# A stack of four graph layers on one core: three transposes are moved from TensorE to VectorE by way of scratch or block loads, rows are scaled on ScalarE, and each engine gets its own order of steps

## The chip, the cores and the metric

The kernel runs on one core of a Trainium2 chip, in one launch. The metric is the device time of a run in microseconds; the median of three runs stands for the kernel. A profile is one execution of the program recorded by the hardware profiler, and all durations below come from such a record.

## The reference

There are 128 graphs of 128 nodes with 256 features (`x`, fp32) and a 128x128 integer adjacency per graph (`adj`, nearly all entries 0 or 1). Four layers run one after the other; each is added to its input and the sum is normalised over the features (mean and variance per row).

```
x = layernorm(x + gat4(x, adj))            # layer 0: 4-head attention over neighbours, elu
x = layernorm(x + gru3(x, adj))            # layer 1: three rounds: aggr = A^T (h W_l); h = GRU(aggr, h)
x = layernorm(x + rel(x, adj) + bias)      # layer 2: one masked sum per relation id 1..4, each times a weight
x = layernorm(x + gat1(x, adj))            # layer 3: 1-head attention over neighbours, elu
```

Below, x1, x2 and x3 are the normalised results of layers 0, 1 and 2. As relation ids above 1 hardly occur, the kernel looks once through the adjacency for one (`scan`, `flag`) and skips the other three relations by a branch when there is none.

## The kernel before

Graphs go through in **units** of two (64 units) for the two attention layers ("pre" is layer 0, "post" layer 3) and the relation layer, and in **halves** of up to four graphs (33 halves, the first and last with two) for the GRU. Half k holds units 2k-1 and 2k. A GRU half of three rounds and two column chunks is a run of 216 matmuls of 512 columns in the split-precision form high*high + high*low + low*high: each fp32 operand is stored as a rounded part (`xt_h`, `ht_h`, `ag_h`) and a remainder (`xt_l`, `ht_l`, `ag_l`).

The order of all the work is written out by hand as text: `FIRST` for the start, `HALF` for one half in the steady stretch, with indices relative to the half t, and `LAST` for the end. A word such as `att_xt(post,-2,0)` is a step; `program_order` turns the text into one list, and `walk` lets each engine go through that list and issue, in order, its own share of every step. All engines so far see the same order. Each engine runs its instructions strictly in order; a step's wait holds up everything behind it on that engine. `SLOTS`, `TAKES` and `take` say which buffer a step takes and what must be over before it is used again. The PSUM banks 0 to 3 (`light`) serve all steps but the GRU gates, which have banks 4 to 7.

The steps that the change speaks of:

- `att_xt` (TensorE line 811, ScalarE 1057, VectorE 1292 and 1297) makes the transposed input of an attention layer, which its projection `att_wh` needs as stationary operand. For layer 3, TensorE turns the four 128x128 pieces of x3 into PSUM, ScalarE copies the rounded part and VectorE the remainder. For layer 0 from unit 6 on (`blocked`), `x_blocks` (SyncE, line 678) loads x as 32x32 blocks in turned block order by eight DMAs of 32 KB, and VectorE turns each block within itself (line 1292).
- `gru_turn0` (TensorE 913, ScalarE 1136, VectorE 1422 and 1424) does the same for x1, the GRU's first state: eight TensorE transposes per half. `gru_hn(k,0,0)`, the first gate matmul of a half that uses it, waits for it; `gru_agg(k,0,c)` reads x1 unturned.
- `rel_adjt` (GpSimd 1498, TensorE 861, ScalarE 1117) turns the adjacency of a unit by two TensorE transposes, after GpSimd has made it fp32. `rel_mask` (GpSimd) makes the mask for `rel_h1`.
- `att_res` adds the residual and takes mean and variance on VectorE; GpSimd makes the reciprocal deviation (`one_over_deviation`, lines 1506, 1508); `att_norm` scales the rows on VectorE (line 1363) into x1 or `out_t`. For layers 1 and 2 (`gru_norm`, `rel_norm`) ScalarE scales the rows (line 1176) with a shift made by VectorE (line 1358) and GpSimd (line 1512).
- `att_pv(post)` ends with VectorE dividing the PSUM result by the softmax sum (line 1346); ScalarE then takes the exponential for elu (line 1111).
- `att_store` is the DMA of `out_t`, issued by ScalarE (line 1191).

## Time and profile before

| what | value |
|---|---|
| median of 3 runs | 2617.6 us (2617.41 to 2618.63) |
| the profiled execution, first to last instruction (span) | 2616.2 us |
| TensorE matmul busy | 2564.6 us, 98% of the span |
| VectorE, ScalarE, GpSimd busy | 79%, 62%, 42% |
| mean granted TensorE clock | 0.992 |
| DMA | 128.99 MB, mean 49 GB/s |

The page gives no time of the profiled execution other than its span; 1.4 us lie between the span and the median of the runs. Busy means that instructions of that engine were under way. A matmul's recorded duration overlaps the next one's, since matmuls are pipelined: what a matmul costs TensorE is read from the distance between two starts.

### The profile page before, as it was taken

The numbers are of one execution on the slowest core, as the hardware profiler recorded it, in microseconds if no ns is written. First come the engines' busy times: TensorE is split into PE (matmuls) and PEld (weight loads), VectorE is DVE, ScalarE is ACT, GpSimd is POOL, SyncE is SP. The second block draws the span as 40 slices with busy tenths as digits, with TensorE's granted clock in tenths as the row PEclk, the third lists the DMA queues.
The fourth block names the chain that finished last, engine by engine and source line by source line (L and its number), as shares of the span: only waits on it lengthen the run. The fifth ranks groups of instructions, "written<-read, shape, count | busy, mean of one in ns | idle before, by whom it ended". The sixth has DMA issues, their size and how long they took to land.

```text
span 2616.2 us, 48544 instructions
## 1 busy us (share of the span) xinstructions
PE 2564.6 (98%) x14979; PEld 2219.6 (85%) x14979; DVE 2064.6 (79%) x5210; ACT 1629.9 (62%) x4153; POOL 1093.8 (42%) x1264
## 2 busy tenths in 40 slices
PE   7999999999999999999999999999999999999995
PEld 6888888888888888888888888888888888888884
DVE  7877887877887877887877887877887877887765
ACT  5556665666665666665666665666665666665553
POOL 1333444443444443444443444443444443444342
PEclk9999999999999999999999999999999999999997
DMA  5212121112121212111212121212121212121000
GB/s 166 78 39 54 33 52 46 52 50 58 32 53 44 54 50 58 32 53 43 54 50 58 31 54 42 55 50 58 31 54 42 55 49 58 31 55 38 27 13 21
DMA packets 265105, 128.99 MB, mean 49 GB/s; under 512 B 139760, under 2 KB 249840, under 8 KB 264816
## 3 DMA queue, kind: packets, MB, share of 16 engines
q1 hardware_dynamic: 245120, 107.97, 15.8%
q10 hardware_dynamic: 19696, 17.44, 2.0%
q8 instruction: 147, 2.41, 0.4%
q14 instruction: 142, 1.16, 0.1%
HBM read 108.27 MB, written 17.08 MB: 48 GB/s over the span
## 4 chain that ended last, share of the span: by engine, by line
PE 94%; DVE 1%; issue 1%; ACT 0%; POOL 0%; POOLq 0%; DVEq 0%; ACTq 0%
PE psum L938 60%; PE psum L792 10%; PE psum L926 6%; PE psum L853 6%; PE psum L975 3%; PE psum L842 3%; PE psum L869 2%; PE psum L811 1%; PE psum L913 1%; PE psum L861 1%; DVE stats L1351 0%; ACT x L1176 0%; POOL rstd L1508 0%; DVE first_scores L1322 0%; DVE moments L1355 0%
## 5 line engine op out<-in xcount | busy, mean ns | idle before, releaser
L938 PE MATMUL psum<-ag_h,wc_h 128*128 128x512 f32 (+1 forms) x1188 | 489.0, 412 | 2.7 <-issue 2.0
L938 PE MATMUL psum<-ht_h,whh_h 128*128 128x512 f32 (+1 forms) x1188 | 483.0, 407 | 0.7 <-ACT g_z L1159 0.6
L938 PE MATMUL psum<-ht_h,whh_l 128*128 128x512 f32 (+1 forms) x1188 | 462.8, 390 | 0.0
L938 PE MATMUL psum<-ag_l,wc_h 128*128 128x512 f32 (+1 forms) x1188 | 461.9, 389 | 0.0
L938 PE MATMUL psum<-ht_l,whh_h 128*128 128x512 f32 (+1 forms) x1188 | 461.7, 389 | 0.0
L938 PE MATMUL psum<-ag_h,wc_l 128*128 128x512 f32 (+1 forms) x1188 | 461.5, 388 | 0.0
L1506 POOL TENSOR_SCALAR rstd<-moments 128x2 f32<-128x2 f32 x256 | 73.3, 286 | 858.6 <-DVE moments L1355 854.1
L1557 POOL TENSOR_TENSOR ht<-ht,g_n 128x512 f32<-128x512 f32 (+1 forms) x198 | 251.7, 1271 | 71.3 <-ACT g_n L1164 63.7
L938 PEld LDWEIGHTS psum<-ht_h,whh_l 128*128 128x128 f32 x1188 | 224.9, 189 | 50.8
L938 PEld LDWEIGHTS psum<-ag_h,wc_l 128*128 128x128 f32 x1188 | 223.4, 188 | 50.5
L938 PEld LDWEIGHTS psum<-ht_l,whh_h 128*128 128x128 f32 x1188 | 225.7, 190 | 40.0
L938 PEld LDWEIGHTS psum<-ag_h,wc_h 128*128 128x128 f32 x1188 | 223.6, 188 | 42.3 <-issue 2.2
L938 PEld LDWEIGHTS psum<-ht_h,whh_h 128*128 128x128 f32 x1188 | 224.9, 189 | 40.2 <-ACT g_z L1159 0.8
L938 PEld LDWEIGHTS psum<-ag_l,wc_h 128*128 128x128 f32 x1188 | 224.7, 189 | 38.8
L1155 ACT ACTIVATE g_r<-psum,bias_rz 128x512 f32<-128x512 f32 (+1 forms) x198 | 132.8, 671 | 156.8 <-PE psum L938 155.9
L1095 ACT ACTIVATE first_scores<-first_scores,first_low 128x128 f32<-128x128 f32 x512 | 198.7, 391 | 50.9 <-DVE first_low L1322 50.7
L1552 POOL TENSOR_TENSOR ht_l<-ht,ht_h 128x1024 fp32r<-128x1024 f32 (+1 forms) x66 | 155.7, 2360 | 176.5 <-DVE ht_h L1455 176.4
L1159 ACT ACTIVATE g_z<-psum,bias_rz 128x512 f32<-128x512 f32 (+1 forms) x198 | 133.2, 673 | 147.0 <-PE psum L938 144.0
L1351 DVE BATCH_NORM_STATS2 stats<-y_t 128x6 f32<-128x256 f32 x512 | 192.2, 417 | 8.9 <-issue 1.4
L1508 POOL TENSOR_TENSOR rstd<-rstd,mhalf 128x2 f32<-128x2 f32 x256 | 186.7, 729 | 21.3
L1065 ACT ACTIVATE wh<-psum 128x264 f32<-128x264 f32 (+1 forms) x256 | 99.7, 390 | 122.1 <-PE psum L792 116.2
L792 PE MATMUL psum<-w_h,xt_h 128*128 128x258 f32 (+1 forms) x512 | 155.6, 304 | 7.6 <-DVE xt_l L1297 7.6
(152 smaller groups left out, 6218.3 us busy)
## 6 DMA issues: line engine op xcount, KB each, us to landing
first_scores<-first_kept SPq DMA_DIRECT2D x116, 256.0 KB, 3.7
adj_i<-in_adj_dram SPq DMA_DIRECT2D x128, 128.0 KB, 3.2
x_in<-in_x_dram SPq DMA_DIRECT2D x64, 256.0 KB, 3.8
out_dram<-out_t ACTq DMA_DIRECT2D x64, 256.0 KB, 2.5
x_blocks<-in_x_dram SPq DMA_DIRECT2D x464, 32.0 KB, 2.1
part<-in_adj_dram SPq DMA_DIRECT2D x32, 256.0 KB, 3.3
adj_g<-in_adj_dram SPq DMA_DIRECT2D x31, 256.0 KB, 3.3
last_scores<-last_kept SPq DMA_DIRECT2D x59, 128.0 KB, 3.0
```

What stands on the lines that cost most here:

```text
L792: last = mm(dst, s, m, start=(k == 0), stop=(k == n - 1))
L853: last = mm(LIGHT[:, i, at:at + L.f], L.turned[pi][:, h if kind == "pre" else q, :], wh[w][:, q, h * L.f:(h + 1) * L.f], start=True, stop= ...
L926: last = mm(LIGHT[:, i, q * P:(q + 1) * P], rows[:, q, c * P:(c + 1) * P], edges[k % 2][:, q, :], start=True, stop=True)
L938: last = mm(dst, s, m, start=(first and k == 0), stop=(last_part and k == len(flat) - 1))
L1065: f(wh[w][:, q, 0:L.cols], LIGHT[:, i, 0:L.cols], ACT.Copy).then_inc(L.wh_ready, 1)
L1095: f(L.scores[ti][:, at, :], L.scores[ti][:, at, :], ACT.Exp, bias=L.low[ti][:, at:at + 1], scale=-1.0, accum_out=L.sum[:, q, h:h + 1]).the ...
L1155: f(g_r[:, nodes_of(k)], R_PS[:, nodes_of(k)], ACT.Tanh, bias=bias_rz[:, c:c + 1], scale=0.5).then_inc(s_r, 1)
L1159: f(g_z[c][:, nodes_of(k)], Z_PS[:, nodes_of(k)], ACT.Tanh, bias=bias_rz[:, 2 + c:3 + c], scale=0.5).then_inc(s_z, 1)
L1351: nc.vector.bn_stats(stats[yi][:, q, :], y_t[yi][:, q, :]).then_inc(s_stats[yi], 1)
L1508: tt(rstd[yi][:], rstd[yi][:], mhalf[:], ALU.pow).then_inc(s_rstd[yi], 1)
L1552: tt(ht_l[k % 2][:, :, nodes_of(k)], ht[k % 2][:, :, nodes_of(k)], ht_h[k % 2][:, :, nodes_of(k)].bitcast(F32), ALU.subtract).then_inc(s_h ...
L1557: tt(ht[k % 2][:, c, nodes_of(k)], ht[k % 2][:, c, nodes_of(k)], g_n[:, nodes_of(k)], ALU.subtract).then_inc(s_d, 1)
```

## The change

- **x1** is no longer turned on TensorE from unit 5 on. `x1_keep` (ScalarE issues the DMA) writes the normalised unit to a DRAM scratch; `x1_blocks` (SyncE) loads it back as blocks by four DMAs of 64 KB; `x1_turn` turns the blocks on VectorE into `ht` and then rounds them on ScalarE into `ht_h`; `x1_low` makes the remainder on VectorE. It replaces `gru_turn0`.
- **x3** goes the same way for layer 3 up to unit 58: `x3_keep`, `x3_blocks`, and `att_xt` on VectorE. The remainder is a step of its own, `att_low`.
- **The adjacency** is loaded a second time as blocks (`post_load`, four DMAs) and turned on VectorE as integers (`rel_adjt`); GpSimd's conversion, TensorE's transposes and ScalarE's copy go.
- `x_blocks` issues four DMAs of 64 KB in place of eight of 32 KB, and the ring `xs` has four buffers for all three uses.
- `att_norm` moves to ScalarE, and the shift of all four norms is made on GpSimd in two instructions; VectorE's part goes.
- `att_exp(post)` reads PSUM and multiplies by the reciprocal sum on ScalarE, once for the exponential and once for `hn`, in two instructions each; VectorE's product goes.
- A step may name an engine (`dve.gru_in(0,0,0)`): that engine's share then stands at this place, and the others' where the plain word stands. `HALF` is written anew; in `FIRST` and `LAST` little moves (`att_exp(post)` earlier).
- The weights of the relations above 1 are loaded by SyncE inside its own branch, not at the start.

```
...
          "pre_pen": 1, "rows": 2, "pre_t": 2, "pre_pt": 2, "pre_hn": 1, "pre_y": 1,
-         "post_pen": 2, "post_t": 1, "post_pt": 1, "post_hn": 1, "post_y": 1, "x2s": 1, "h1": 1, "mt": 1, "adjt": 2, "x3": 2, "xs": 2,
-         "adjg": 1, "nodes": 1, "agg": 1, "prep": 4, "scan": 3, "adjf": 1, "out": 1, "yr": 1, "yf": 1, "x1": 3}
+         "post_pen": 2, "post_t": 1, "post_pt": 1, "post_hn": 1, "post_y": 1, "x2s": 1, "h1": 1, "mt": 1, "adjt": 2, "x3": 2, "xs": 4,
+         "adjg": 1, "nodes": 1, "agg": 1, "prep": 4, "scan": 3, "adjb": 1, "out": 1, "yr": 1, "yf": 1, "x1": 3}
 TAKES = {
...
-    return kind == "pre" and u >= BLOCKED
+    return u >= BLOCKED if kind == "pre" else u < POST_BLOCKED
...
-att_pv(post,-3,1)
-gru_z(-1,1,1)  att_exp(post,-3,1)
-gru_in(-1,1,1)
-gru_agg(0,0,0)
-gru_agg(0,0,1)  att_spread(pre,1,0,0)  att_spread(pre,1,0,1)  att_store(post,-3,0)  rel_norm(-2,0)  att_res(post,-3,1)
-        att_scores(pre,1,0,0)  att_scores(pre,1,0,1)  pre_load(1,1)
+att_exp(post,-3,1)  x1_low(0,1)  dve.gru_z(-1,1,1)  dve.att_res(post,-3,1)  dve.gru_in(-1,1,1)
+gru_z(-1,1,1)
+gru_in(-1,1,1)  att_spread(pre,1,0,0)  dve.gru_agg(0,0,0)
+gru_agg(0,0,0)  rel_bias(-2,1)  rel_norm(-2,0)  x3_keep(-2,0)
+gru_agg(0,0,1)  att_res(post,-3,1)  att_scores(pre,1,0,0)  att_spread(pre,1,0,1)  x3_blocks(-2,0)
+        act.att_scores(pre,1,0,1)  gru_n(-1,1,1)  pre_load(1,1)  att_scores(pre,1,0,1)  act.gru_hn(0,0,0)
...
+gru_z(0,0,0)  rel_adjt(-2,1)  rel_mask(-2,1)  att_xt(post,-2,0)
+gru_in(0,0,0)  att_low(post,-2,0)  dve.gru_in(0,0,0)  gru_new(-1,1,1)  gru_split(-1,1)
...
+gru_rzh(0,1,0)  gru_fin(-1,0)  rel_mask(-1,0)  rel_bias(-1,0)
+gru_r(0,1,0)  att_norm(pre,1,1)
+gru_z(0,1,0)  x1_keep(1,1)  dve.gru_z(0,1,0)  x1_turn(1,0)  rel_adjt(-1,0)  att_spread(post,-2,1,0)
+gru_in(0,1,0)  dve.x1_turn(1,0)  dve.gru_in(0,1,0)  x1_low(1,0)  att_scores(post,-2,1,0)  post_load(-1,1)
+        gru_fin(-1,1)  gru_norm(-1,0)
+gru_hn(0,1,1)  att_norm(post,-2,0)  att_prob(post,-2,1)  act.gru_hn(0,1,1)  gru_n(0,1,0)  x1_blocks(1,1)
+        att_xt(pre,2,0)  att_low(pre,2,0)  dve.x1_turn(1,1)  pool.rel_rest(-1,0)  att_store(post,-2,0)  x_blocks(2,1)
+gru_rzh(0,1,1)  rel_h1(-1,0)
+gru_r(0,1,1)  x1_turn(1,1)  gru_new(0,1,0)  att_pt(post,-2,1,0)  att_rows(pre,2,0)  pe.gru_z(0,1,1)  act.x1_turn(1,1)
+        att_wh(pre,2,0,0)  att_wh(pre,2,0,1)  gru_norm(-1,1)  rel_y1(-1,0)  att_pv(post,-2,1)  rel_rest(-1,0)
 """
 
...
+X1_BLOCKED = 5
+POST_BLOCKED = 59
...
+    moved = {(e, s) for e, s in placed_order if e}
+
+    def order_of(engine):
+
+        return [s for e, s in placed_order if e == engine or not e and (engine, s) not in moved]
...
+            def post_load(u):
+                load_adj("post_load", u)
+                take(sp, "adjb", "post_load", u)
+                blocks = adj[2 * u:2 * u + 2].rearrange("g (b i) (f j) -> f i (g b) j", i=TURN, j=TURN)
+                for f in range(P // TURN):
+                    sp.dma_start(adj_b[f * TURN:(f + 1) * TURN].rearrange("i (m j) -> i m j", j=TURN), blocks[f]).then_inc(s_adjb, 16)
...
+            def load_blocks(i, blocks):
+                for f in range(P // TURN):
+                    sp.dma_start(xs[i][f * TURN:(f + 1) * TURN].rearrange("i c (m j) -> i c m j", j=TURN),
+                                 blocks[f].rearrange("i c g b j -> i c (g b) j")).then_inc(s_xs[i], 16)
...
+            def x1_blocks(u):
+                i = take(sp, "xs", "x1_blocks", u)
+                sp.wait_ge(s_x1_kept[u % 2], 16 * ((u - X1_BLOCKED) // 2 + 1))
+                load_blocks(i, x1_kept[u % 2].rearrange("g (b i) (c f j) -> f i c g b j", i=TURN, f=P // TURN, j=TURN))
...
-            def rel_adjt(u):
-                i = take(pe, "light", "rel_adjt", u)
-                pe.wait_ge(s_adjf, u + 1)
-                for q in range(2):
-                    last = turn(LIGHT[:, i, q * P:(q + 1) * P], adj_f[:, q, :], ident[:])
-                last.then_inc(s_adjt_ps, 1)
...
+                if kind == "pre":
+                    act.wait_ge(L.hn_ready, u + 1)
+                    f(y_t[Y_OF[kind]][:].rearrange("p q d -> p (q d)"), L.hn[:], ACT.Exp).then_inc(L.ex_ready, 1)
+                    return
+                i = slot("light", "att_pv", kind, u)
+                act.wait_ge(L.pv_psum, u + 1)
+                act.wait_ge(L.inv_ready, u + 1)
+                for q in range(2):
+                    last = f(y_t[Y_OF[kind]][:, q, :], LIGHT[:, i, q * D:(q + 1) * D], ACT.Exp, scale=L.inv[:, q, 0:1])
+                last.then_inc(L.ex_ready, 1)
+                take(act, kind + "_hn", "att_pv", kind, u)
+                for q in range(2):
+                    last = f(L.hn[:, q * D:(q + 1) * D], LIGHT[:, i, q * D:(q + 1) * D], ACT.Copy, scale=L.inv[:, q, 0:1])
+                last.then_inc(L.hn_ready, 1)
...
+            def x1_turn(u):
+                k = half_of(u)
+                act.wait_ge(s_ht0, u + 2)
+                f(ht_h[k % 2][:, :, unit_columns(u)], ht[k % 2][:, :, unit_columns(u)], ACT.Copy).then_inc(s_ht0_h, 1)
...
+            def att_norm(kind, u):
+                if kind == "pre":
+                    k, at = half_of(u), 2 * place_of(u)
+                    if u == units(k)[0]:
+                        take(act, "x1", "att_norm", kind, u)
+                    scale_rows(Y_OF[kind], u, x1[k % 3][:, at:at + 2, :], s_x1)
+                else:
+                    take(act, "out", "att_norm", kind, u)
+                    scale_rows(Y_OF[kind], u, out_t, s_outn)
...
+            def x3_keep(u):
+                act.wait_ge(s_x3, u + 1)
+                after(act, LAY["post"].xt_high, u - 1)
+                act.dma_start(x3_kept[u % 2].rearrange("g n d -> n g d"), x3[slot("x3", "rel_norm", u)][:]).then_inc(s_x3_kept[u % 2], 16)
+
+            def x1_keep(u):
+                act.wait_ge(s_x1, u + 1)
+                if u - 2 >= X1_BLOCKED:
+                    act.wait_ge(s_ht0, u)
+                at = 2 * place_of(u)
+                act.dma_start(x1_kept[u % 2].rearrange("g n d -> n g d"), x1[half_of(u) % 3][:, at:at + 2, :]).then_inc(s_x1_kept[u % 2], 16)
...
-                if yi >= 2:
-                    dve.wait_ge(s_mom[yi], uses * 2 + 2)
-                    ts(shift[yi][:], moments[yi][:, :, 0], -1.0, None, ALU.mult).then_inc(s_minus[yi], 1)
-
-            def normalise(yi, uses, dst, semaphore):
-                dve.wait_ge(s_rstd[yi], uses + 1)
-                for q in range(2):
-                    last = ts(dst[:, q, :], y_t[yi][:, q, :], moments[yi][:, q, 0:1], rstd[yi][:, q:q + 1], ALU.subtract, ALU.mult)
-                last.then_inc(semaphore, 1)
...
+            def rel_adjt(u):
+                ai = take(dve, "adjt", "rel_adjt", u)
+                dve.wait_ge(s_adjb, 64 * (u + 1))
+                nc.vector.transpose(adj_t[ai][:], adj_b[:]).then_inc(s_adjt, 1)
...
+            def x1_turn(u):
+                k = half_of(u)
+                i, rounds = ring("xs", "x1_blocks", u)
+                dve.wait_ge(s_fin_ps, 2 * k - 3)
+                dve.wait_ge(s_xs[i], 64 * (rounds + 1))
+                stand(dve)
+                nc.vector.transpose(ht[k % 2][:, :, unit_columns(u)], xs[i][:]).then_inc(s_ht0, 1)
+
+            def x1_low(u):
+                k = half_of(u)
+                dve.wait_ge(s_ht0_h, u + 2)
+                tt(ht_l[k % 2][:, :, unit_columns(u)], ht[k % 2][:, :, unit_columns(u)],
+                   ht_h[k % 2][:, :, unit_columns(u)].bitcast(F32), ALU.subtract).then_inc(s_ht0_l, 1)
...
-                if yi >= 2:
-                    pool.wait_ge(s_rstd[yi], uses + 1)
-                    pool.wait_ge(s_minus[yi], uses + 1)
-                    tt(shift[yi][:], shift[yi][:], rstd[yi][:], ALU.mult).then_inc(s_shift[yi], 1)
+                pool.wait_ge(s_rstd[yi], uses + 1)
+                for q in range(2):
+                    last = ts(shift[yi][:, q:q + 1], moments[yi][:, q, 0:1], -1.0, rstd[yi][:, q:q + 1], ALU.mult, ALU.mult)
+                last.then_inc(s_shift[yi], 1)
...
```

## Rows read from the trace of the kernel before

**Rows 1.** The page: busy time by engine, and shares of the chain that ended last.

```profile
PE 2564.6 (98%) x14979; PEld 2219.6 (85%) x14979; DVE 2064.6 (79%) x5210; ACT 1629.9 (62%) x4153; POOL 1093.8 (42%) x1264
...
PE 94%; DVE 1%; issue 1%; ACT 0%; POOL 0%; POOLq 0%; DVEq 0%; ACTq 0%
```

**Rows 2.** Windows: length, busy us (instructions) by engine, clock, DMA share, GB/s.

```profile
1300.00:1378.51 78.51, 78.51 (x457) 67.91 (x456) 63.16 (x161) 50.36 (x128) 34.21 (x39) 1.00 0.18 48
...
1348.00:1350.00 2.00, 2.00 (x14) 1.74 (x13) 1.94 (x9) 0.69 (x1) 0.00 (x0) 1.00 0.90 211
...
2540.00:2560.00 20.00, 14.88 (x104) 13.62 (x104) 10.74 (x29) 9.07 (x23) 9.96 (x13) 0.91 0.04 14
```

**Rows 3.** Timeline of TensorE, 1327 to 1330 us: start, duration, line, operands.

```profile
1327.07 0.39 PE L938 MATMUL psum<-ht_h,whh_l 128*128 128x512 f32 x1
1327.31 0.60 PE L811 MATMUL psum<-ident,x 128*128 128x128 f32 x4
1327.66 0.48 PE L938 MATMUL psum<-ag_h,wc_h 128*128 128x512 f32 x1
1327.98 0.40 PE L938 MATMUL psum<-ag_l,wc_h 128*128 128x512 f32 x1
1328.21 0.39 PE L938 MATMUL psum<-ag_h,wc_l 128*128 128x512 f32 x1
...
1328.90 0.39 PE L938 MATMUL psum<-ag_h,wc_l 128*128 128x512 f32 x1
1329.14 0.38 PE L861 MATMUL psum<-ident,adj_f 128*128 128x128 f32 x2
1329.27 0.48 PE L938 MATMUL psum<-ag_h,wc_h 128*128 128x512 f32 x1
1329.59 0.40 PE L938 MATMUL psum<-ag_l,wc_h 128*128 128x512 f32 x1
```

**Rows 4.** Groups of TensorE instructions: count, busy us, mean ns, idle before.

```profile
L811 PE MATMUL psum<-ident,x 128*128 128x128 f32 x256 | 39.7, 279 | 2.8 <-ACT x L1176 2.8
L913 PE MATMUL psum<-ident,x 128*128 128x128 f32 x256 | 38.5, 273 | 0.5 <-DVE x L1363 0.5
...
L861 PE MATMUL psum<-ident,adj_f 128*128 128x128 f32 x128 | 24.6, 274 | 3.4 <-POOL adj_f L1498 3.4
```

**Rows 5.** Groups of VectorE instructions, columns as in the rows above.

```profile
L1422 DVE CAST ht_h<-ht 128x512 fp32r<-128x512 f32 (+1 forms) x66 | 54.2, 821 | 9.2 <-ACT ht L1136 9.2
L1363 DVE TENSOR_SCALAR x<-y_t,moments,rstd 128x256 f32<-128x256 f32 x128 | 51.1, 440 | 1.9 <-POOL rstd L1508 1.9
...
L1346 DVE TENSOR_TENSOR last_hn<-psum,last_inv 128x512 f32<-128x512 f32 x64 | 44.2, 691 | 13.5 <-PE psum L853 4.3 <-DVE last_inv L1341 1.0
...
L1292 DVE STREAM_TRANSPOSE xt_f<-x_blocks 128x512 f32<-128x512 f32 x58 | 39.8, 686 | 0.0
...
L1306 DVE STREAM_TRANSPOSE score_rows<-wh 128x64 f32<-128x64 f32 x117 | 28.1, 240 | 3.7 <-ACT wh L1065 0.8
```

**Rows 6.** Groups of ScalarE and GpSimd instructions, same columns.

```profile
L1176 ACT ACTIVATE x<-y_t,shift,rstd 128x256 f32<-128x256 f32 x256 | 139.0, 595 | 8.4 <-POOL shift L1512 8.4
...
L1111 ACT ACTIVATE y_t<-last_hn 128x512 f32<-128x512 f32 x64 | 40.2, 628 | 61.3 <-DVE last_hn L1346 61.3
...
L1057 ACT ACTIVATE xt_h<-xt_f 128x512 fp32r<-128x512 f32 x58 | 36.6, 632 | 91.9 <-DVE xt_f L1292 91.9
...
L1512 POOL TENSOR_TENSOR shift<-shift,rstd 128x2 f32<-128x2 f32 x128 | 32.2, 252 | 10.0
...
L1105 ACT ACTIVATE last_turned<-psum 128x256 f32<-128x256 f32 x64 | 23.9, 373 | 2.2 <-PE psum L842 2.2
```

**Rows 7.** DMA issues of the page: count, size each, median us from issue to landing.

```profile
out_dram<-out_t ACTq DMA_DIRECT2D x64, 256.0 KB, 2.5
x_blocks<-in_x_dram SPq DMA_DIRECT2D x464, 32.0 KB, 2.1
```

**Rows 8.** Timeline of SyncE's queue: one burst of block loads.

```profile
1300.86 3.92 SPq L678 DMA_DIRECT2D x_blocks<-in_x_dram  x8
```

**Rows 9.** ScalarE's issue of the stores, by line: duration ns min/median/max, first and last.

```profile
L1191 ACTq DMA_DIRECT2D out_dram<-out_t x64: 378/378/444, 251.2 to 2613.6; - x64
```

More of the change, by code:

```diff
@@ new lines @@
+gru_r(0,0,1)  att_spread(pre,1,1,0)
+gru_z(0,0,1)
+gru_in(0,0,1)  att_prob(post,-2,0)  x3_blocks(-2,1)  dve.att_res(pre,1,0)  att_res(pre,1,0)  rel_norm(-2,1)
+        pool.gru_n(0,0,1)  x3_keep(-2,1)
+gru_agg(-1,2,0)  gru_n(0,0,1)
+gru_agg(-1,2,1)  att_pt(post,-2,0,0)  att_scores(pre,1,1,0)
+gru_hn(-1,2,0)
+gru_rzh(-1,2,0)  gru_new(0,0,1)  gru_split(0,0)  att_exp(post,-2,0)  att_pv(post,-2,0)  att_xt(post,-2,1)
+        att_low(post,-2,1)  att_scores(pre,1,1,1)
+gru_r(-1,2,0)  att_spread(pre,1,1,1)
@@ L210 @@
 gru_r(-1,0,0)  gru_n(-2,1,1)
-gru_z(-1,0,0)  att_xt(post,-5)
+gru_z(-1,0,0)  att_xt(post,-5)  att_low(post,-5)
 gru_in(-1,0,0)
@@ L275, in steps_of @@
         name, args = word[:-1].split("(")
-        steps.append((name,) + tuple(a if a in ("pre", "post") else int(a) for a in args.split(",") if a))
+        engine, _, name = name.rpartition(".")
+        steps.append((engine, (name,) + tuple(a if a in ("pre", "post") else int(a) for a in args.split(",") if a)))
     return steps
@@ L289, in placed @@
     u = 2 * k - 1 + a[1]
-    if name == "x_blocks" and not blocked("pre", u):
+    if name == "x_blocks" and not blocked("pre", u) or name in ("x3_keep", "x3_blocks") and not blocked("post", u):
+        return []
+    if name in ("x1_keep", "x1_blocks", "x1_turn", "x1_low") and u < X1_BLOCKED:
         return []
@@ L300, in from_end @@
         return (name,) + a[:at] + (a[at] + (halves if name.startswith("gru") else 2 * halves - 2),) + a[at + 1:]
[L302 removed]
+    first, last = [s for _, s in steps_of(FIRST)], [from_end(s) for _, s in steps_of(LAST)]
     apart = set(first) | set(last)
[L304 removed]
+    middle = [(e, s) for t in range(-2, halves + 3) for e, step in steps_of(HALF) for s in placed(step, t, halves)]
     scans = [("scan", i) for i in range(SCANS) if ("scan", i) not in apart]
     out = []
[L307 to L309 removed]
+    for e, s in middle:
+        if (e, s) == ("", ("rel_rest", 0)) and ("flag",) not in apart:
+            out += [("", ("flag",)), ("", ("learn",))]
         if s[0] in ("att_rows", "att_spread", "att_scores") and ("att_direct",) + s[1:3] + (0,) in apart:
@@ L312, in program_order @@
         if s not in apart:
-            out.append(s)
-            if s[0] in ("gru_hn", "gru_rzh", "gru_r", "gru_z") and scans:
-                out.append(scans.pop(0))
+            out.append((e, s))
+            if not e and s[0] in ("gru_hn", "gru_rzh", "gru_r", "gru_z") and scans:
+                out.append(("", scans.pop(0)))
     assert not scans
-    return first + out + last
+    return [("", s) for s in first] + out + [("", s) for s in last]
 def bass_gnn_stack(nc, x, adj, L0_gnn_W, L0_gnn_a_src, L0_gnn_a_dst, L1_gnn_weight, L1_gnn_w_ih,
```

281 lines of the change are left out of this document (131 added, 150 removed).

## The prediction

> **What bounds the kernel now.** I read four views in this order. First the page: TensorE has matmuls under way for 98% of the span and carries 94% of the chain that ended last [rows 1]. The reader is to see that no other engine has more than 1% of that chain. Second the windows, because a share over the whole span mixes start, steady stretch and end: one half of the GRU with its share of units is a period of 78.51 us in the middle, and TensorE is busy for 78.51 of it at full clock [rows 2]. VectorE has 63.16 us of it (80%), ScalarE 50.36 (64%), GpSimd 34.21 (44%). Near the end this is over: from 2540 to 2560 TensorE has 14.88 of 20 us, so there a chain through several engines sets the time. Third the timeline of TensorE, because "busy" is drawn from overlapping records: the starts of neighbouring 512-column matmuls lie 0.23 to 0.24 us apart without a hole [rows 3], so the stretch is really full and an instruction taken from TensorE there shortens it by its whole distance. Fourth the groups of the three kinds of transposes that go [rows 4], for their counts.
>
> **What leaves TensorE.** The price of a transpose is read from starts. Around four x3 transposes, the gate matmul before them starts at 1327.07 and the second one after them at 1327.98: 0.91 us for two gate distances and four transposes. Two distances are 2 x 0.235 = 0.47 (1327.98 to 1328.21 is 0.23, and 0.24 occurs as well), so four cost 0.44 us, 0.11 each [rows 3]. The two adjacency transposes: 1328.90 to 1329.59 is 0.69, less 0.47 is 0.22, again 0.11 each. This includes the slower first gate matmul behind such a group, so it does not matter how the groups are cut. The mean of 273 to 279 ns of one [rows 4] is not the price: it holds the overlap.
>
> Counts: the adjacency loses all 128. x3 has 256, four per unit; units 0 to 58 go: 236. x1 has 256; units 5 to 63 go: 236. That is 600 transposes, 600 x 0.11 = 66.0 us, or 2.2 us in each of about 30 halves; a period becomes 78.5 - 2.2 = 76.3 us, if nothing else takes TensorE's place.
>
> **What VectorE gets and loses**, per half. Added: two turns of x1 and two of x3 at 0.686 us, the row of the same instruction on x, and two adjacency turns of 256 columns, which no row shows: between 0.240 (64 columns) and 0.686 (512) [rows 5], on a straight line 0.43. Sum 2.74 + 0.86 = 3.6 us. Taken away: eight row scalings of 0.44 (3.5), two products for `hn` of 0.69 (1.4), two casts of 0.82 (1.6): 6.5 us. Remainder steps stay (`x1_low` for line 1424). Net 63.2 - 2.9 = 60.3 of 76.3 us, 79%: its load is as it was. VectorE turns only 32x32 blocks, so the DMA has to put blocks in turned order; x already goes that way [rows 5, 7].
>
> The Trainium skill, in "VectorE: DVE Perf Modes", The three transpose paths and the rules behind it, advises TensorE for a full 128x128 transpose where PSUM will do as the destination. The rows agree that TensorE is cheaper by instruction (0.44 us for four against 0.686), and by that alone the change would be a loss of 0.25 us for each four; but here the 0.44 are on the engine that is full.
>
> **What ScalarE gets**, per half: eight scalings at 0.595 (the row of the same operation for x2 and x3) = 4.8; two casts of x1 at 0.632 = 1.3; for each of two units four instructions of 128x256 from PSUM in place of one exponential of 0.628: the nearest rows are 0.373 (same size and source, no scale) and 0.595 (with scale and bias, from SBUF), so 1.7 to 3.5 for both, I take 2.6 [rows 6]; four more DMA issues at 0.378 [rows 9] = 1.5. Sum 10.2, without what it is rid of (copies of x1 and the adjacency). 50.4 + 10.2 = 60.6 of 76.3 us, 79%. VectorE stands at 80% now while TensorE has no hole, so a load of that size can be hidden; if it were not, its cover is gone and each microsecond late at a step that TensorE waits for costs 30 us over the kernel.
>
> **GpSimd**: 16 small instructions for the shift in place of four of 0.252 [rows 6]; at that price + 3.0 us, to 37 of 76.3. Ahead of each normalised row lies about 0.5 us more (two of them behind the power). **SyncE**: 32 block issues per half in place of 16. One takes 3.92 / 8 = 0.49 us now [rows 8]; with twice the bytes each between 0.49 and 0.98, so + 7.8 to + 23.5 us of its queue, which has room. **DMA**: the share is 0.18 over a period and up to 0.90 for two microseconds in a burst of one unit's blocks [rows 2]. Per half there will be five more such bursts (two x1, two x3, two half-sized for the adjacency) and four stores: about 5 x 2.2 / 76 = 0.14 and a little for the stores, to about 0.35 to 0.4. It does not bind. The larger `xs` ring, the weights of the skipped relations, and split `att_low` cost nothing on TensorE; the remainder still ends before the same projection.
>
> **The longer way of x1.** This is the place where a gain can be given back. From the shift being ready to the remainder: two scalings 1.19, the store 2.5 from issue to landing, four issues 1.96, landing of the last at 2.1 [rows 6 to 8], turn 0.69, cast 0.63, remainder 0.69: 9.8 us. In the new text the second unit's scaling stands behind ScalarE's share of `gru_r(0,1,0)`, and `gru_hn(0,0,0)` of the next half needs the result. Between them TensorE has 48 gate matmuls (48 x 0.235 = 11.3 us) and some 60 smaller ones of 0.11 to 0.12 (about 6.6): 18 us against 9.8 and perhaps 2 for gate activations in between. Six microseconds are spare. A narrower place is on VectorE's queue: `dve.x1_turn(1,1)` stands ahead of its share of `rel_h1(-1,0)`, on which `rel_y1` on TensorE waits. Up to that, TensorE has 42 gate matmuls and 26 small ones: 9.9 + 3.0 = 12.9 us; the way up to the turn is 8.4, with 0.7 for the remainder and about 2 for the gates 11.1. Some 2 us are spare. For x3 (`x3_keep` in `gru_agg(0,0,0)`, projection in `gru_hn(0,0,1)`) the count is similarly narrow. So I cost the stalls at nothing, with an upper bound below.
>
> **Start and end.** `FIRST` keeps its TensorE transposes but for the adjacency. At the end TensorE is not full [rows 2], so about ten adjacency transposes there give nothing: 1.1 us of the 66. Each scaling in the closing chain takes 2 x (0.595 - 0.440) = 0.3 more and up to 0.5 for the shift: 0.8 for the last store; the four relation norms ahead of it have 0.25 more each. Together 1.8, I take 2; bounds 0 and 5.
>
> **The sum.** 2616.2 - 66.0 + 1.1 + 2.0 = 2553.3 us of span; the runs lie 1.4 above the profiled span, so 2554.7, say 2555 us.
>
> **The rivals.**
>
> *Part of it is given back* (2585 us). At one of the narrow places the data come some 1 us after their slack in each of 30 halves: + 30 us. For it: in-order queues, four steps newly on ScalarE, a DMA write and a read in each of two chains. Against it: 2 us or more spare by the count above.
>
> *The scratch comes late* (slower, 2645 us). The blocks of x1 or x3 hold up VectorE's queue at the turn. With 2 us spare, the point at which it decides is 4.2 us late (2 + 2.2: the gain is gone); at 5 us late it costs 30 x 3 = 90 us: 2645. For it: all blocks are pieces of 32 elements, SyncE may take 2 us longer for each set of four, the store must land before the load is issued, and bursts at 0.90 share queue behind each other [rows 2]. Against it: eight issues of the same pieces land 2.1 us after the issue now [rows 7]. The Trainium skill, in "DMA: Bandwidth & Descriptors", Specifications, states that pieces below 512 bytes do not run at line rate, and in its account of one DMA that the wait for the write to land is most of the fixed 2 us; the trace's 2.5 us for a store agrees, and by its 2.1 us for a load of such pieces the low rate is not what a set of blocks waits for.
>
> *The transposes were hidden anyway* (2617 us, no change): then the starts in the timeline would show holes at the groups; they don't [rows 3], and little speaks for it, but a give-back of just 2.2 us per half would look the same.
>
> **How the numbers follow.** No lasting stall: 0.63, with 2546 to 2566 of its own (0.125 us per transpose at the low end; 5 us at the end and 0.2 us per half at the high one). Part given back: 0.22, 2566 to 2605. No change: 0.04. Scratch late: 0.11. The range of 2545 to 2592 leaves out the scratch, no change, and the worst part of the second case. About 0.2% (5 us) can be told from no change: faster 0.85, same 0.04, slower 0.11.
>
> **What would show it.** Right: a period of about 76.3 us with TensorE full in it; lines for x1, x3 and adjacency transposes gone but for 20 + 20; VectorE and ScalarE near 79%. Wrong: idle time of TensorE in the middle, put down to VectorE's remainder (`xt_l`, `h_l` or `ht_l`), with VectorE's turn waiting for a DMA; or ScalarE's gates late behind a scaling. A period of 76.3 with a longer end would say that the end was mis-sized; a period below 75.9, that a transpose costs TensorE more than 0.13.

## The result, and the profile after

The changed kernel takes 2609.15 us (median of six runs, 2608.08 to 2611.09) against 2617.51 us for the kernel before beside it: a ratio of 0.9964, 95% interval 0.9952 to 0.9975. It is faster, as forecast, but by 8.4 us and not by 62. That is outside the range of 2545 to 2592. The profiled execution has a span of 2607.8 us.

The page of the changed kernel: busy time by engine, the two groups of the row scaling, and the DMA issues through the scratch.

```profile
PE 2514.1 (96%) x14379; PEld 2158.4 (83%) x14379; DVE 1962.8 (75%) x4883; ACT 1779.6 (68%) x4536; POOL 1240.7 (48%) x1584
...
L1237 ACT ACTIVATE x<-y_t,shift,rstd 128x256 f32<-128x256 f32 x384 | 208.6, 593 | 57.4 <-POOL shift L1597 57.1
...
L1597 POOL TENSOR_SCALAR shift<-moments,rstd 128x1 f32<-128x1 f32 x512 | 193.3, 390 | 26.7
...
x_kept<-x ACTq DMA_DIRECT2D x118, 256.0 KB, 2.2
x_blocks<-x_kept SPq DMA_DIRECT2D x472, 64.0 KB, 2.4
```

600 matmuls fewer and 50.5 us of TensorE's busy time less than in [rows 1]: the transposes are gone. But TensorE is no longer full. The windows of the changed kernel, one period in the middle and the stretch near the end (columns as in [rows 2]):

```profile
1300.00:1377.87 77.87, 76.87 (x438) 65.90 (x437) 60.13 (x151) 54.97 (x141) 38.88 (x50) 1.00 0.34 79
2540.00:2560.00 20.00, 16.67 (x119) 16.46 (x120) 10.29 (x29) 10.68 (x25) 6.18 (x11) 0.83 0.08 20
```

The period is 77.87 here instead of 78.51, and TensorE stands still for 1.00 us of it. In the kernel before, the waits view of TensorE from 300 to 2400 us is empty. In the changed kernel it has three lines: the line waited for, us in total, times, longest.

```profile
PE psum L850 <- DVE xt_l L1384: 20.2, 28, 0.9
PE psum L900 <- ACT first_scores L1145: 8.8, 27, 0.9
PE psum L988 <- DVE ag_l L1519: 0.9, 3, 0.3
```

27 or 28 times in 27 halves means once in each half, and both belong to one place: `att_pt(pre,1,0,1)` waits for ScalarE's `att_prob`, and right after it `att_wh(post,-2,0,0)`, the projection of x3, waits for x3's remainder (`xt_l`). The waits view counts from the modelled end of the last matmul; by distances of starts, as in [rows 3], the stops of these 27 halves come to 39.7 us.

Where the 8.4 us come from, between the first aggregation of half 4 (300.36 us before, 301.19 after) and that of half 31 (2420.53 and 2407.46): start 0.8 us longer; 27 periods of 78.525 and 78.010, 13.9 saved; from there to the end 195.67 and 200.34, 4.7 longer (mean granted clock of that end: 0.91 and 0.90).

The timeline of the changed kernel at that place, one half (start us, duration, engine, line, in brackets the idle time before and its releaser):

```profile
1314.40 0.41 DVE L1444 BATCH_NORM_AGGREGATE moments<-stats 128x2 f32<-128x6 f32 x2
1314.60 1.95 PE L976 MATMUL psum<-edges,x 128*128 128x128 f32 x16
...
1315.01 0.46 POOL L1592 TENSOR_SCALAR rstd<-moments 128x2 f32<-128x2 f32 x1 [4.55 <-DVE moments L1444]
1315.55 1.00 POOL L1594 TENSOR_TENSOR rstd<-rstd,mhalf 128x2 f32<-128x2 f32 x1
1316.65 1.03 POOL L1597 TENSOR_SCALAR shift<-moments,rstd 128x1 f32<-128x1 f32 x2
...
1317.78 1.10 ACT L1237 ACTIVATE x<-y_t,shift,rstd 128x256 f32<-128x256 f32 x2 [1.43 <-POOL shift L1597]
1318.91 0.37 ACTq L1263 DMA_DIRECT2D x_kept<-x  x1
1319.32 0.60 ACT L1204 ACTIVATE ag_h<-psum 128x512 fp32r<-128x512 f32 x1 [0.44 <-ACT x L1237]
1319.81 2.44 ACT L1136 ACTIVATE first_scores<-first_scores,wh 128x128 f32<-128x128 f32 x8
...
1321.10 2.59 SPq L709 DMA_DIRECT2D x_blocks<-x_kept  x4
1321.11 0.69 DVE L1403 SCALAR_TENSOR_TENSOR first_scores<-first_scores 128x512 f32<-128x512 f32 x1 [0.47 <-ACT first_scores L1136]
...
1326.00 0.43 DVE L1463 STREAM_TRANSPOSE adj_t<-adj_b 128x256 int32<-128x256 int32 x1
1326.36 0.66 DVE L1378 STREAM_TRANSPOSE xt_f<-x_blocks 128x512 f32<-128x512 f32 x1
...
1327.12 0.63 ACT L1107 ACTIVATE xt_h<-xt_f 128x512 fp32r<-128x512 f32 x1
...
1327.30 0.63 PE L900 MATMUL psum<-ident,first_scores 128*128 128x128 f32 x4 [0.31 <-ACT first_scores L1145]
...
1327.78 0.69 DVE L1384 TENSOR_TENSOR xt_l<-xt_f,xt_h 128x512 fp32r<-128x512 f32 x1 [0.76 <-ACT xt_h L1107]
...
1328.62 0.36 PE L850 MATMUL psum<-w_h,xt_h 128*128 128x258 f32 x1 [0.69 <-DVE xt_l L1384]
```

The half's first aggregation starts at 1314.60. The reader is to see two lines of work that start at GpSimd and end within a microsecond of each other. One is ScalarE's queue: it stands 1.43 us at the scaling of x3 for GpSimd's shift, and the second half of `gru_agg`, the scores and `att_prob` stand behind it. The other is x3's own line: scaling, store (landed 1321.04), four loads (the last landed 1325.51), turn, cast, remainder. VectorE takes up the turn 0.85 us after the blocks have landed, without waiting for a DMA: the score steps, `gru_z` and the adjacency's turn stand ahead of it in VectorE's queue, and the score steps had waited for ScalarE (1321.11). In this half, then, ScalarE's line is the later one and reaches x3's turn by way of VectorE's queue.

### The profile page after: what moved, and what is told of

The parts are those of the page before. It is cut to its first block and busy times, and to the rows that moved or that the text cites. A ratio compares the mean times of both kernels' runs of the same rounds, so it can differ in the third digit from the quotient of the medians.

```text
span 2607.8 us, 48430 instructions
## 1 busy us (share of the span) xinstructions
PE 2514.1 (96%) x14379; PEld 2158.4 (83%) x14379; DVE 1962.8 (75%) x4883; ACT 1779.6 (68%) x4536; POOL 1240.7 (48%) x1584
## 5 line engine op out<-in xcount | busy, mean ns | idle before, releaser
L988 PE MATMUL psum<-ht_h,whh_h 128*128 128x512 f32 (+1 forms) x1188 | 476.9, 401 | 1.4 <-ACT g_z L1220 1.4
L1643 POOL TENSOR_TENSOR ht<-ht,g_n 128x512 f32<-128x512 f32 (+1 forms) x198 | 264.6, 1336 | 252.0 <-ACT g_n L1225 251.8
L1592 POOL TENSOR_SCALAR rstd<-moments 128x2 f32<-128x2 f32 x256 | 66.5, 260 | 664.7 <-DVE moments L1444 657.1
L988 PEld LDWEIGHTS psum<-ht_h,whh_l 128*128 128x128 f32 x1188 | 223.8, 188 | 50.5
L988 PEld LDWEIGHTS psum<-ag_l,wc_h 128*128 128x128 f32 x1188 | 224.4, 189 | 39.7
L1237 ACT ACTIVATE x<-y_t,shift,rstd 128x256 f32<-128x256 f32 x384 | 208.6, 593 | 57.4 <-POOL shift L1597 57.1
L1594 POOL TENSOR_TENSOR rstd<-rstd,mhalf 128x2 f32<-128x2 f32 x256 | 206.4, 806 | 21.3
L1597 POOL TENSOR_SCALAR shift<-moments,rstd 128x1 f32<-128x1 f32 x512 | 193.3, 390 | 26.7
L1525 DVE SCALAR_TENSOR_TENSOR g_hn<-g_r,g_hn 128x512 f32<-128x512 f32 (+1 forms) x198 | 135.7, 685 | 82.4 <-ACT g_r L1216 82.4
```

Source lines behind the costliest of these rows:

```text
L988: last = mm(dst, s, m, start=(first and k == 0), stop=(last_part and k == len(flat) - 1))
L1237: last = f(dst[:, q, :], y_t[yi][:, q, :], ACT.Identity, bias=shift[yi][:, q:q + 1], scale=rstd[yi][:, q:q + 1])
L1525: stt(g_hn[c][:, nodes_of(k)], g_r[:, nodes_of(k)], 1.0, g_hn[c][:, nodes_of(k)], ALU.add, ALU.mult).then_inc(s_t1, 1)
L1592: ts(rstd[yi][:], moments[yi][:, :, 1], EPS, None, ALU.add).then_inc(s_eps[yi], 1)
L1594: tt(rstd[yi][:], rstd[yi][:], mhalf[:], ALU.pow).then_inc(s_rstd[yi], 1)
L1597: last = ts(shift[yi][:, q:q + 1], moments[yi][:, q, 0:1], -1.0, rstd[yi][:, q:q + 1], ALU.mult, ALU.mult)
```

## The experiments

Theories at the start: **Q**, ScalarE's queue stands for GpSimd's shift, and all behind it comes late; **R**, the round trip through the scratch is last (the prediction's slower rival in a small size); **L**, ScalarE simply has too much work in that stretch. e6 adds **N**: the schedule has no room anywhere, so that a stop removed at one place turns up at the next. In the table the period is the mean over the same 27 halves, the waits are those of TensorE from 300 to 2400 us in the waits view.

| run | time us | ratio to before, 95% interval | period us | waits us |
|---|---|---|---|---|
| changed kernel | 2609.2 | 0.9964 [0.9952, 0.9975] | 78.01 | 29.9 |
| e4 adjacency alone | 2604.8 | 0.9958 [0.9942, 0.9975] | 78.11 | 0 |
| e1 shift partly on VectorE | 2607.6 | 0.9967 [0.9954, 0.9979] | 77.90 | 29.3 |
| e2 x3 on TensorE | 2597.8 | 0.9927 [0.9911, 0.9944] | 77.67 | 8.5 |
| e3 blocks of x for x3 | 2608.2 | 0.9967 [0.9956, 0.9979] | 77.99 | 29.2 |
| e5 scaling behind scores | 2623.2 | 1.0017 [1.0008, 1.0027] | 78.57 | 47.9 |
| e6 TensorE's gates first | 2611.6 | 0.9977 [0.9967, 0.9986] | 78.14 | 32.3 |
| e56 both | 2628.0 | 1.0038 [1.0024, 1.0052] | 78.67 | 49.1 |
| e25 e5, x3 on TensorE | 2596.1 | 0.9916 [0.9900, 0.9933] | 77.57 | 5.3 |
| e7 x3 scaled on VectorE | 2712.4 | 1.0358 [1.0340, 1.0377] | 81.88 | 114.7 |
| e8 `gru_agg` ahead of scaling | 2595.7 | 0.9919 [0.9902, 0.9937] | 77.58 | 23.0 |
| e9 store issued by SyncE | 2594.7 | 0.9914 [0.9896, 0.9931] | 77.52 | 22.8 |
| e10 e8 and e9 | 2591.2 | 0.9895 [0.9878, 0.9911] | 77.37 | 22.3 |
| e11 e10, adjacency behind | 2589.4 | 0.9890 [0.9873, 0.9906] | 77.36 | 22.4 |
| e12 e10, gates first | 2575.2 | 0.9836 [0.9820, 0.9852] | 76.82 | 6.0 |
| e13 e10, last five on VectorE | 2585.2 | 0.9876 [0.9859, 0.9892] | 77.37 | 22.4 |
| e14 e12 and e13 | 2572.1 | 0.9829 [0.9816, 0.9843] | 76.87 | 7.0 |
| e15 e12 without e10 | 2593.3 | 0.9911 [0.9895, 0.9926] | 77.46 | 12.1 |

**The price of a transpose (e4).** The kernel before with only the adjacency turned on VectorE.

```
-    turn(LIGHT[:, i, q * P:(q + 1) * P], adj_f[:, q, :], ident[:])     # TensorE, two a unit
+    nc.vector.transpose(adj_t[ai][:], adj_b[:])                        # VectorE, blocks loaded by post_load
```

> The kernel before with the adjacency part alone: loaded again as blocks by four DMAs in post_load, turned on VectorE, mask from integers; order of steps as before. If a transpose costs TensorE 0.11 us and nothing takes its place: 128 x 0.11 = 14 us less 1 us at the end, 2604.5. If other work or waits fill the time: 2617.

The time is the one that was expected for 0.11 us a transpose; its four runs spread from 2602.3 to 2607.5 us. Four transposes a half less gave a period 0.415 us shorter, 0.104 each, and no stop. This one part alone gives as much as the whole change (the two intervals overlap).

**Which line is last (e1, e2, e3).** e1 gives VectorE the negated mean of x3's shift back, so that GpSimd has one instruction there:

```
+    if yi == 2: ts(shift[yi][:], moments[yi][:, :, 0], -1.0, None, ALU.mult)      # VectorE
+    if yi == 2: tt(shift[yi][:], shift[yi][:], rstd[yi][:], ALU.mult); return     # GpSimd
```

> The changed kernel, but the shift of layer 2's norm is made as before (minus the mean on VectorE, one product on GpSimd). Its trace shows TensorE stopping at one place in each half, 1.4 us, at att_wh(post,-2,0,0). Theory Q (queues): ScalarE stands 1.4 us at rel_norm for GpSimd's two shift instructions, and all behind it (ag_h, att_scores, att_prob, the cast of x3) is late; so with a shift that is 0.8 us shorter the stop is 0.8 us shorter, 28 x 0.8 = 22 us, about 2587. Theory R (round trip): the way of x3 through scratch is last; its head is the same shift, so also about 2587. Theory L (ScalarE simply has too much to do in that line): no change, 2609.

The single instruction took 0.74 us in place of 1.03 for the two, ScalarE still stood 1.33 us, and the stops stayed. The time is the one that L asked for, but the shift became 0.3 us shorter and not 0.8: the lever was too short to judge Q.

e2 turns x3 on TensorE again (`POST_BLOCKED = 59` becomes `0`):

> The changed kernel, but x3 is turned on TensorE again (four transposes per unit, no x3_keep, no x3_blocks). 236 transposes at 0.11 us are + 26 us of TensorE. Theory R: the stop of 1.4 us per half goes, 2609 - 40 + 26 = 2595. Theories Q and L: ScalarE's cast of x3 still stands behind att_prob, so most of the stop stays and the transposes come on top: 2625 to 2635.

The stop for `att_prob` went and the one for x3's remainder fell from 20.2 to 8.5 us, which is worth more than the eight transposes a half that came back. The time is what R asked for (2595) and not what Q did (2625 to 2635). Q's number had left out, though, that the issue of the store goes from ScalarE's queue as well, and with it the turn from VectorE's; so e2 does not part the two theories.

e3 loads blocks of x, which need no store, in place of x3's, so that layer 3 works on another input:

```
-    sp.wait_ge(s_x3_kept[u % 2], 16 * (u // 2 + 1))
-    load_blocks(i, x3_kept[u % 2].rearrange(...))
+    load_blocks(i, x[2 * u:2 * u + 2].rearrange(...))
```

> The changed kernel, but x3_blocks loads the blocks of x instead of those of x3 and does not wait for the store (x3_keep still stores), so layer 3 works on another input. The scratch round trip is off the path; all queues keep their instructions. Theory R: the stop goes, about 2570. Theories Q and L: no change, 2607 to 2610.

The waits view of e3, lines as in the changed kernel:

```profile
PE psum L849 <- DVE xt_l L1383: 19.2, 28, 0.7
PE psum L899 <- ACT first_scores L1144: 8.9, 27, 0.9
```

Nothing moved: with the blocks there early, TensorE stops as long as before. So in the changed kernel as it stands the scratch is not what comes last; R is refuted for it.

**Moving ScalarE's and TensorE's order (e5, e6, e56, e25).** e5 puts ScalarE's scaling and store of x3 behind `gru_agg`'s second half and four scores; e6 lets TensorE do 24 gate matmuls ahead of the place; e56 does both; e25 is e5 with x3 on TensorE.

```
e5   gru_agg(0,0,0)  rel_bias(-2,1)  rel_norm(-2,0)
     gru_agg(0,0,1)  att_res(post,-3,1)  att_scores(pre,1,0,0)  act.rel_norm(-2,0)  x3_keep(-2,0)  ...
e6   gru_hn(0,0,1)  pe.gru_rzh(0,0,1)  att_rows(post,-2,0)  att_pt(pre,1,0,0)  ...
```

> Only ScalarE's order is changed: the relational layer's row scaling and the store of x3 stand behind gru_agg's second half and the first four score instructions, so that ScalarE does these while GpSimd still makes the shift. Theory Q (the line behind the row scaling comes late because ScalarE stands 1.4 us there for GpSimd): att_prob starts 1 to 1.4 us earlier, TensorE's wait for it (0.47 us a half) goes, that for x3's remainder (0.86 us a half) falls to 0.4 or less, because the scaling itself starts only some 0.3 us later; period 77.0 or less, time 2580 to 2592. Rival L (ScalarE has too much work in that stretch, whatever its order): within 4 us of 2609.

> Only TensorE's order is changed: the 24 matmuls of gru_rzh(0,0,1), some 2.8 us, stand ahead of att_pt(pre,1,0,0), so that the two places where TensorE stops are reached that much later. Theory Q and theory L alike (the work is late by under 1.5 us at one place, and elsewhere there is room): the stops of that place go, period about 76.5, time 2566 to 2578. Rival N (the schedule has no room anywhere, what is given at one place is taken at the next): stops turn up at a later place, in all 25 us or more over 27 halves, time 2590 or more.

> Both orders of the two runs before. Theory Q: nothing is late by more than the 2.8 us given, so the period is 76.5 and the time 2564 to 2574, no more than 6 us under the run with TensorE's order alone. Rival N (no room anywhere): 2585 or more.

> x3's transposes back on TensorE (8 a half, 0.88 us) together with ScalarE's order of the first run of this call. Theory Q: the 0.48 us a half at which TensorE still stopped with x3 on TensorE goes, period 77.1 to 77.2, time 2580 to 2586. Rival L: as with x3 on TensorE alone, 2597 within 4.

e5 is slower than either of its theories allowed. e6 and e56 went against Q and L and came out as N had it: over its limits of 2590 and 2585 us, with the stops at a later place. In e5 the scores themselves came late: the timeline of e5 shows ScalarE waiting for their rows, and then VectorE waiting for x3's blocks.

```profile
1321.84 1.28 ACT L1136 ACTIVATE first_scores<-first_scores,wh 128x128 f32<-128x128 f32 x4 [0.69 <-DMA first_scores<-first_kept]
1323.02 1.08 ACT L1237 ACTIVATE x<-y_t,shift,rstd 128x256 f32<-128x256 f32 x2
...
1330.85 0.71 DVE L1378 STREAM_TRANSPOSE xt_f<-x_blocks 128x512 f32<-128x512 f32 x1 [1.28 <-DMA x_blocks<-x_kept]
```

The scaling started 4.46 us after the half's first aggregation (1318.56) in place of 3.18 (1317.78 - 1314.60), and the store and loads behind it became last: TensorE's waits for `xt_l` rose from 20.2 to 44.8 us. So x3's own line has less than 1.3 us to spare beside ScalarE's. Theory Q alone falls; theory **Q2** takes its place: both lines end at that place, nearly together. In e6 the stop came out elsewhere on the same queue. The waits view of e6:

```profile
PE psum L1025 <- DVE first_turned L1422: 16.4, 27, 0.6
PE psum L988 <- ACT g_z L1220: 14.4, 27, 1.8
```

The gates that were moved ahead write the sums of z, which ScalarE must have read first, and that reading stands behind `att_prob`. The other line is the turning back of the previous half's state, which waits for VectorE's `first_turned`. So e6 does not say that there is no room, only that these two orders stand in the way; e12 moves both. e25 hardly differs from e2 (2596.1 and 2597.8), against what Q asked for (2580 to 2586).

**The two lines one by one (e7, e8, e9).** e7 scales x3 on VectorE as the kernel before does for `att_norm`, with the store issued by SyncE; e8 puts only `gru_agg`'s second half ahead of ScalarE's scaling; e9 moves only the issue of the store to SyncE.

```
e7   + ts(dst[:, q, :], y_t[2][:, q, :], moments[2][:, q, 0:1], rstd[2][:, q:q + 1], ALU.subtract, ALU.mult)   # VectorE
e8   gru_agg(0,0,1)  act.rel_norm(-2,0)  x3_keep(-2,0)  att_res(post,-3,1)  att_scores(pre,1,0,0)  ...
e9   - act.dma_start(x3_kept[...], x3[...])      + sp.dma_start(x3_kept[...], x3[...])   # ahead of x3_blocks
```

> x3's rows are scaled on VectorE as in the kernel before (two instructions a unit, from mean and rstd, no shift from GpSimd), and SyncE issues the store of x3; all else as in the changed kernel. Theory Q2 (two lines of nearly one length end at that place: ScalarE's line that stands for GpSimd's shift, with the scores, att_prob and the cast behind it; and x3's own line from the scaling over store, loads and turn): both become 1.4 us or more shorter, the two stops (1.33 us a half) go, period 76.4 to 76.7, time 2566 to 2578. Rival V (VectorE, with 1.5 us a half more, or SyncE, with two issues more, becomes the late one): stops of 15 us or more over 27 halves, time 2585 or more.

> Only ScalarE's order: gru_agg's second half (0.60 us), whose sums are in PSUM by then, stands ahead of the row scaling and the store; the scores stay behind. Theory Q2: the scaling starts as before (it waits for the shift), everything behind it some 0.6 us earlier: the stop for att_prob (0.47 us a half) goes, the one for x3's remainder falls from 0.86 to some 0.3; time 2578 to 2592. Rival L (ScalarE's or another engine's total work decides, or x3's line alone): 2600 or more.

> Only the store of x3 is issued by SyncE, right ahead of the loads of its blocks, in place of ScalarE. Theory Q2: ScalarE's line becomes 0.44 us shorter, x3's own line stays: the stop for att_prob goes, that for x3's remainder falls to 0.4 to 0.5; time 2582 to 2594. Rival V (SyncE is the late one): slower than 2609.

e8 and e9 each took 13 to 15 us off, with the same work on ScalarE in e8: L is refuted. Both still ended just above the times that Q2 asked for. The waits views, first of e8, then of e9:

```profile
PE psum L850 <- DVE xt_l L1384: 21.1, 28, 1.4
PE psum L900 <- ACT first_scores L1145: 1.9, 6, 0.7
```

```profile
PE psum L855 <- DVE xt_l L1384: 21.9, 28, 1.4
PE psum L905 <- ACT first_scores L1150: 0.9, 3, 0.6
```

The stop for `att_prob` fell from 8.8 to 1.9 and 0.9 us, as expected; the one for x3's remainder stayed at 21 to 22 us, which was not. e7 missed what Q2 asked for by over 130 us. Its timeline:

```profile
1374.32 1.00 POOL L1598 TENSOR_TENSOR rstd<-rstd,mhalf 128x2 f32<-128x2 f32 x1
1375.29 1.29 POOL L1632 TENSOR_TENSOR x_b<-x,bias_rel 128x512 f32<-128x512 f32 x1
...
1375.39 1.74 DVE L1460 SCALAR_TENSOR_TENSOR y_t<-last_hn,y_t 128x512 f32<-128x512 f32 x1
...
1379.38 0.72 DVE L1447 TENSOR_SCALAR x<-y_t,moments,rstd 128x256 f32<-128x256 f32 x2
```

The deviation is there at 1375.3, but VectorE comes to the scaling at 1379.38, behind the residual, the statistics, `gru_in` and `gru_agg` that stand ahead of it in its queue: x3 is scaled 6.75 us after the half's first aggregation (1373.35) in place of 4.28, though the shift is saved. Rival V held, by the place in the queue and not by VectorE's load. The period is 3.9 us longer than in the changed kernel, and the waits view of e7 shows three stops of TensorE in each half:

```profile
PE psum L855 <- DVE xt_l L1380: 45.5, 27, 3.5
PE psum L993 <- ACT g_r L1221: 35.6, 26, 2.1
PE psum L993 <- DVE ag_l L1523: 33.3, 26, 1.6
```

**Which line ends last then, and is there room elsewhere (e10 to e13).** e10 is e8 and e9 in one; e11 turns the adjacency behind x3's blocks (`dve.rel_adjt(-2,1)` after `att_xt(post,-2,0)`); e12 is e10 with TensorE's gates first, and now ScalarE's cast of x3 stands behind its reading of z and `gru_r(0,0,1)` ahead of `gru_turn(-1,1,0)`; e13 is e10 with x3 of the last five units scaled on VectorE, without the shift.

```
e12  gru_r(0,0,0)  att_prob(pre,1,0)
     gru_hn(0,0,1)  pe.gru_rzh(0,0,1)  att_rows(post,-2,0)  att_pt(pre,1,0,0)  ...
     gru_rzh(0,0,1)  pe.gru_r(0,0,1)  gru_turn(-1,1,0)  att_pv(pre,1,0)  ...
```

> gru_agg's second half first on ScalarE and the store of x3 issued by SyncE, the two edits that each gave some 14 us, in one kernel. Theory Q2, with ScalarE's line the last: the second edit takes another 0.44 us off it, the stop for x3's remainder falls from 0.93 to about 0.5 us a half, time 2578 to 2588. Rival D (x3's own line over the store and the loads is last by now): 2591 to 2597, as each alone.

> As the run before, and VectorE turns the adjacency (0.43 us) behind x3's block and not ahead of it. If VectorE's queue is what x3's turn still waits for: another 8 to 12 us less. If the loads' landing or ScalarE's line is: within 4 us of the run before.

> As the first run of this call, and TensorE does gru_rzh(0,0,1) ahead of att_pt(pre,1,0,0), with ScalarE's reading of z ahead of the cast of x3 and gru_r(0,0,1) ahead of the turning back. Theory Q2 (late by little at one place, room elsewhere): all stops of the half go, period 76.4 to 76.7, time 2564 to 2576. Rival N (no room: the stop comes out at another place): 2580 or more.

> As the first run of this call, with the rows of x3 of the last five units scaled on VectorE, without GpSimd's shift. If the longer end of the changed kernel comes from the shift and ScalarE's scaling in the chain of the last units (some 1 us each): 2 to 5 us less than the first run. If from the loads through the scratch or from elsewhere: no difference.

e10 brought 4 us more than e8 or e9 alone, by its expectation at the edge of rival D. e11 decides it: nothing changes in time, but in VectorE's waits view (300 to 2395 us) x3's turn now waits for the DMA in 25 halves, where in e10 it does so in 6. First e10, then e11:

```profile
DVE xt_f L1378 <- DMA x_blocks<-x_kept: 2.6, 6, 0.8
```

```profile
DVE xt_f L1378 <- DMA x_blocks<-x_kept: 12.9, 25, 1.3
```

With ScalarE's line shortened, x3's own line, scaling to landing, is last. e12 shows that the rest of the half has room for it, and N falls (2580 us or more): the time is inside what was expected, the period falls to 76.82, a little above the 76.4 to 76.7 expected, and the waits of TensorE fall to these.

```profile
PE psum L993 <- ACT g_r L1221: 4.3, 13, 0.7
PE psum L855 <- DVE xt_l L1384: 1.7, 5, 0.6
```

e13 is about the end. From the first aggregation of half 31 to the end it takes 195.08 us where e10 takes 200.35, the kernel before 195.67. In the waits view of TensorE from 2460 us on, the waits for the scaled x3 and for its remainder, first in e10, then in e13:

```profile
PE psum L874 <- ACT x L1242: 8.1, 2, 5.4
PE psum L855 <- DVE xt_l L1384: 5.4, 3, 2.2
```

```profile
PE psum L855 <- DVE xt_l L1386: 6.7, 3, 2.9
...
PE psum L874 <- DVE x L1455: 3.3, 2, 2.1
```

The wait for the scaled x3 is 4.8 us shorter, the one for the remainder 1.3 longer, so these two give 3.5 of the 5.3 us. Much of the rest is the clock: from 2460 to 2510 us the mean granted clock is 0.93 in e10 and 1.00 in e13. In e10 it fell to its lower level (1.2 GHz) for 3.4 us at 2465.6, behind a wait of 1.9 us for `ag_l`; e11 and e13 have the same wait there, and it did not fall. e11, with the end of e10 and a clock of 0.97 in that stretch, takes 198.8 us from half 31 to the end, which leaves 3.7 us for the scaling.

**The best version, and what it needs (e14, e15).** e14 is e12 and e13 together; e15 is e12's orders of TensorE and ScalarE without e8's and e9's edits.

> The two best edits together: TensorE's gates first with both edits to x3's scaling and store (2575.2), and the last five units scaled on VectorE (5.9 us). If they lie at different places and add: 2567 to 2572, ratio to the kernel before about 0.982. If one hides the other: 2573 or more.

> The changed kernel with only the orders of TensorE and of ScalarE's z and cast from that run, without the two edits to x3's scaling and store. If TensorE's 2.8 us alone give room enough: 2575 within 4. If ScalarE's line, 0.9 us later here, still stops TensorE (at z, as in the first run with TensorE's order): 2584 to 2600.

e14 takes 2572.1 us, 1.7% under the kernel before and 1.4% under the changed one; its time lies at the border of the two expectations. The edits lie at different places; in the medians the second adds 3.2 us and not 5.9, which is near the 3.7 us that the scaling gave in e13. e15 stays 18 us above e12, as its second expectation had it, but it stops at x3's remainder (10.0 us) and hardly at z (0.5): TensorE's order alone gives room, but not enough. It takes both.

## Why the prediction was wrong

**The step that failed** is "For x3 (`x3_keep` in `gru_agg(0,0,0)`, projection in `gru_hn(0,0,1)`) the count is similarly narrow. So I cost the stalls at nothing". The count was made for x1 and not for x3. From the timeline after, x3's own line runs from its mean and variance (ready at 1314.81) over GpSimd's three steps, the scaling and the store (landed 1321.04) to the last block's landing, 10.7 us; e10, where nothing stands ahead of the turn, adds 2.4 from landing (1315.15) to projection (1317.55): 13.1 us. TensorE without the stops would be at that projection after 12.3 us: in e10 its eight transposes of `att_pt` start 11.6 us after the half's first aggregation and take 0.9, and the mean and variance are ready 0.2 us after that aggregation. So this line is 0.8 us late in every half, and e10's remaining waits are 22.3 / 27 = 0.8. In the changed kernel as it stands ScalarE's line is later still: the projection starts 14.0 us after the half's first aggregation (1328.62 - 1314.60), in e10 13.2 (1317.55 - 1304.33). For x1, where the count was made, TensorE has no such wait, and VectorE's turn of x1 waits only for PSUM.

A term of x3's line that was mis-sized is GpSimd's. The prediction gave the shift about 0.5 us ahead of each row. Here deviation and shift take 0.46 + 1.00 + 1.03 = 2.5 us, and in the same half four microseconds later 0.23 + 0.71 + 0.50 = 1.4 (the last section shows both). By this estimate the line would be in time at the shorter durations; no run shows that.

**A line that the prediction did not count** is ScalarE's queue behind the scaling: `att_prob`, 1.43 us late for GpSimd's shift and 0.4 for the store's issue. It was named at the end ("ScalarE's gates late behind a scaling") and in the rule that each microsecond late at a step costs some 30 us over the kernel, but given no place. e8 and e9 priced it: 13 to 15 us for 0.6 and 0.44 us.

The sum, term by term. Forecast, 62.9 us less; measured on the profiled spans, 8.4.

- *Transposes* (forecast 0.11 us each, 2.2 a half): 0.104 in e4; in the changed kernel 13.9 + 39.7 of stops = 53.6 us over 27 halves, 2.0 a half. Right in kind, 5.8 us less in these halves.
- *Stalls* (forecast 0): 39.7 us. This is most of the miss.
- *Start and end*: forecast 3.5 less (the transposes there, less 1.1 and 2.0), measured 5.5 more, a miss of 9.0. Of the end, e13 beside e11 shows about 3.7 us to be the shift and scaling of x3 in the closing chain, which the prediction had at 1.0 for four norms.
- *Loads*: VectorE 60.3 forecast, 60.1 of a period measured; GpSimd 37 and 38.9; DMA share 0.35 to 0.4 and 0.34; ScalarE 60.6, without what it was rid of, and 55.0. The adjacency's turn was put at 0.43 and takes 0.435, an issue of 64 KB at 0.49 to 0.98 and takes 0.63. That no engine is overloaded was right, and it did not matter.

**The rivals.** What happened is "part of it is given back" by its mechanism, 1 us or more late at one narrow place in each half; its price of 30 us was put on one place, and the result lies past the rival's upper end of 2605 us: the two stops there (39.7), start and end (9.0) and the smaller gain by the transposes (5.8) made it 54.5. "The scratch comes late" is refuted by e3 as the cause in the changed kernel; but once e8 and e9 have shortened ScalarE's queue, x3's line through the scratch is the last one, 0.8 us late and not 5. "Hidden anyway" is refuted by e4 and e12.

**What stays open.** Why the start is 0.8 us longer was not tried (TensorE's wait for the first load of x is 9.3 us there and 8.7 in the kernel before), nor was a price for x1's part alone. That x3's own line is the last in e10 rests on the waits for its blocks in e11; e10 with the blocks of x, as in e3, would show it directly and was not run. With the stops nearly gone and the end repaired, e14 is still 17 us above the forecast: 0.55 us a half more than 76.3, of which its stops are 0.4 by distances of starts.
